# Two transformer layers on one core: value copies ahead of DMA issues, gates of two batches in one product, the experts inside the main program, and a new TensorE order

## Chip, cores and metric

The kernel runs on 1 core of a Trainium2 chip. The metric is the device time of one execution in microseconds (us), as the median of several runs.

## What is computed

Input x has 4 batches of 1024 tokens of 128 values (float32). The reference, cut to its core:

```python
x = x + attn0(layernorm(x), W_qkv, W_out)          # causal, 16 heads of 8
x = x + real(ifft(fft(layernorm(x)) @ w)) + bias   # one 128x128 matrix in effect
x = x + attn1(layernorm(x), Wq, Wk, Wv, Wu, bu)    # causal, 16 heads of 8, Wq/Wk/Wv shared by the heads
x = x + moe(layernorm(x))
# moe: g = gelu(xt @ wg1 + bg1); probs = softmax(g @ wg2)  (8 experts), the two largest kept;
#      h = gelu(xt @ w_in[e]); y = sum_e gates[:, e] * (h @ w_out[e])
```

## The kernel before

Each of the 2 layers x 4 batches x 4 head groups is a group, numbered n = 0 to 31 in that order. A group has these items, and each item has its part on several engines:

- `score` (18 per group, letter r in `LINES`): TensorE makes rows of scores in a ring of two pairs of PSUM banks, VectorE takes block maxima (L925).
- `shift` (H): VectorE turns the maxima into a shift, TensorE transposes it (L540), VectorE copies it out (L989), SyncE sends it by DMA into `q_rows` (L475). Only then can the units of the group run.
- `unit` (36 per group, u): TensorE makes scores again, transposed (L563), in three PSUM banks; ScalarE takes the exponential out of the bank into `probs` (L710); GpSimd masks the diagonal blocks (L852).
- `values` (12 per group, v): TensorE multiplies `probs` with the values (L586), four heads side by side in four column tiles of 32; `copy` (c) and `out` (O) bring the result back to rows.
- `rows` (w): SyncE loads the split queries and keys of group n from DRAM, 18 DMAs. `store` writes the splits to DRAM; a batch's stores must have landed before its rows are loaded.
- x: all work between the attentions: layer norms (`stats`, `rstd`, `norm`), transposes (`turn`, `turn_att`), projections, splits of queries and keys into three bfloat16 parts (`part` for batch 0, `split` on GpSimd for the others), output projection (`mix`), the Fourier layer (`ffn`), gates and logits of the experts.

The table `LINES`, written by a planner, has one letter per item; `whole_order` turns it into one list `ORDER`. Every engine walks through `ORDER` and does its own part of each item, so one list sets the order of all engines, the DMA queues of SyncE and ScalarE with them. Semaphores keep the data right.

At the start, ScalarE does the casts of batch 0 (L783, L787), issues the stores of the first four heads of the keys (L386), waits until these stores have landed, issues half of the row loads of group 0 (L376, L380), issues the stores of the other twelve heads of the keys (L386 again), and after that copies the values of batch 0 out of PSUM (L710). GpSimd fills both row blocks of `k_rows` with ones in two long memsets (L815) before anything else needs it.

At the end, a second program (`experts`, its own block, L1075 on) does the mixture of experts. For each batch and expert, TensorE makes `hidden` (L1096: 4 products of 512 columns), ScalarE a Gelu (L1131), TensorE the second product (L1109: 16 of 128 columns), and VectorE adds it to x with the gate as factor (L1191). It begins when all four batches have their logits (L700), and VectorE computes the gates of all four batches at once (L1164 to L1183). The gates and logits of a batch are items of `ORDER`: per batch two products of 512 columns (L692), two Gelus, eight products of 8 columns (L700), one copy.

Of the kernel before, what the change touches and what calls it, by code (L numbers as in the profile page):

```python
# [5 lines left out]
FP32 = mybir.dt.float32  # L6
# [87 lines left out]
def masks_before(n, pb):  # L94
# [19 lines left out]
    "xxxxxxxxxxxxxxxxxxxxxxwwwxxxxxxxxxxxxxxxxxrxxxxxxxrrrrrrrrrrrrrrrrrrrHrrr",  # L114
    "uuuruxxuruuruvuuxvuvruruxuvcruuruvruxruurvuruxrxuruxxuruvHuxxruruvuruxxruuvruruxxruwr",
    "uuvuruvruuvcruuurvuOuruuxxvvruuuvcxrurxuuvruuxxxxxuvururuvuuuuvuuuuvuuuwxvvvHxcrrxO",
    "uruxruuruuruvxururuxruuvxuvruruxxuruvcurxxruuvruruxxxxxuxrurvuuuvxHuurruvuruuvruuuwr",
    "uruvuruuvruuruvcuruurvuOuruuvvruuuvcruruuvruuurvuurvuuuvHururuuvruuuwr",
    "uruvuvruruuvcruuurvuOuruuvvruxruuvcruurxvruruuvuruuxxuuuvuHuruvuuurvuruuwr",
    "uuvuruvruuuvcrrxuuuvOuruuruuvrxuuvruuvcruuurxvruxruuruvuruxruvxuHuuvruruuvruw",  # L120
    "uuvruvruuuvcruruuvOuruuvvruuuvcruruuvruruuvruuuruvruxxuuuHvuruuuvuruuwrvvx",
    "uruuvcruuruOuuruvrxuruuvuruvruuxvcrxuruvruxxruuvruruxruuurvuxHuuvrxuruxxuruvruuxrxuw",
    "urvuvruruxxruurvcxrxuuOuuruvruuvxxruvruuuvcxrxruuuvurxuvHuxruruvuruxurvuruuruuruuvruwr",
    "uuvvruuuvcruuruvOuruuvruvuruuvcruuruvuruuxxuuuvuHuruvuuvxruuururuuruw",
    "uuruvrxuruuvuruvruuvcruuurvxOuxruruvuuvruxxruruvcuxxuuvuuHuvuruuvruuvrurxuuvruw",
    "uuruuruuruvrxuuvruuvcruuruvxOuruxruvuruvuruvcruxxruuvuruxHuuvruruxruuvruuuvruwr",
    "uuvrxuxxruruuvvruuxruuvcruuruvxOuruxxruuruvuruvuruvcruxxxxxxHuvxruruxuvruruxuvruruuvruruuwvr",
    "uuvuvruruuvcuruurvuOuruuvruuvruxxuuuvcHuruuvxuvruuruvruuuvrxuuruuruuruw",
    "uvrxuruxuvruvuruxrxuvcruuurvuOuruuvruuvruxxuuvcuHuruvuvxuruuvruuruvruuuvrxuruuw",
    "uruuruuruvuvrxuurxuvcruuruvOuruxxruvuruvruxruvcruxHuuvxruruxxuruvruxrxuuruvruruxxruuvruw",  # L130
    "uxxruruvxxuruuvvruuruvcrxuuuvOxuuHuvrurvxuxruurvcuurxvruuvruruuvruruuvruuuruvruuuwr",
    "uruvuvruuruvcruuuxxuuuvuHuOuuuvxvruruuvcuruurxvuruvurxuuvruruxruuurvruuvruw",
    "uxruvruvxuruuvcruuruvOuruuvuxxuuuvuHuvcruuuxvruuvruruuvxruuuvruuruuruvurxuwr",
    "uxuvruvuruxrxuvcruuurvuOuruxruruxurxuvuruvuxxHruvcruxxruurvuruxxruruxxxxxxruvrxuruuvruuvruuuwvr",
    "uruuvuvruruuvcuuuvHOuuurvvruxruuvcruurxvruuvruruuuruvruuuruvruuruuruvuruw",
    "uruvuvruruuvcxxuuuvuuHOuuvxuvruruuvcuruurxvuruvurxuurvuruxruruuvruuxruvruuuwr",
    "uruvuvruuruvcruuuvOuHuuvurruvuuruvcuruurvuruvuruuruvruruuvruuuruvruuuwr",
# [16 lines left out]
def preparation(layer, b):  # L154
# [16 lines left out]
    if (layer, b) == (0, 0):  # L171
        return steps + [q0, q1, k0, k1] + [("part", which, step) for step in range(4) for which in (0, 1)] + stores + [v0, v1]
# [189 lines left out]

NEWTON = 3
POLISH = 4 * NEWTON + 1
SEED_SCALE = 2.0 ** -65 / 1.485


def load_rows(m, engine, n, rows_loaded, tiles=(0, 1)):
# [900 lines left out]
```

## Time and profile before

| | |
|---|---|
| median of 3 runs | 1204.84 us (1204.25 to 1209.23) |
| the profiled execution, its own time | 1204.83 us |
| its span (first to last instruction in the trace) | 1203.1 us |
| TensorE (PE) busy | 1122.7 us, 93% of the span |
| VectorE (DVE) / ScalarE (ACT) / GpSimd (POOL) busy | 901.9 / 770.6 / 401.8 us |
| granted TensorE clock, mean over the span | 0.976 |

All times below are us from the start of the span. The stages in the trace: preparation of batch 0 and the first scores (0 to 75), groups 0 to 31 (75 to 948), end of the last batch's attention, its norm, gates and logits (948 to 971), experts (971 to 1203). A busy share is a mean over these; what an edit is worth is read in its own stage, from what ended the wait there.

### The profile page before, as it was taken

The page shows a single profiled execution, that of the slowest core. Times are in us where ns is not written, and L with a number is a line of the kernel's source. Part 1 is how long each engine was busy: PE and PEld are TensorE (multiplying, and loading weights), DVE is VectorE, ACT ScalarE, POOL GpSimd, SP SyncE. Part 2 cuts the span into 40 slices and gives each one's busy share as a digit, 9 for nine tenths or more (in the row PEclk, how much of TensorE's full clock was granted, in tenths as well). Part 3 has the DMA queues.
Part 4 walks back from the last instruction along what each step waited for, and adds up shares of the span by engine and source line. Part 5 has one row for each costly group of instructions (what it writes and reads, how often), then busy time and mean ns, then how long its engine had stood idle before and what let it go on. Part 6 is the DMA issues. An engine that isn't in the chain of part 4 may idle for free. (4 is left out here: it accounts for less than half of the span.)

```text
span 1203.1 us, 26830 instructions
## 1 busy us (share of the span) xinstructions
PE 1122.7 (93%) x9927; PEld 542.4 (45%) x9927; DVE 901.9 (75%) x1461; ACT 770.6 (64%) x1398; POOL 401.8 (33%) x667
## 2 busy tenths in 40 slices
PE   4579899999999999999999999999999799999997
PEld 2224343333444344434434434433343367777776
DVE  7689898988989899988998999998892262233233
ACT  3137687877777777777777787887878543223322
POOL 3405351526545545562573522242252000000000
PEclk9669999999999999999999999999999999999999
DMA  3412421111311021011113110111100000000000
GB/s 114 134 47 55 123 81 28 29 29 46 89 29 28 28 81 28 28 56 55 30 35 97 29 29 28 28 36 43 32 2 2 1 1 1 17 0 17 0 19 18
DMA packets 36120, 47.35 MB, mean 39 GB/s; under 512 B 8864, under 2 KB 16160, under 8 KB 36000
## 3 DMA queue, kind: packets, MB, share of 16 engines
q1 hardware_dynamic: 34716, 44.43, 13.0%
q8 instruction: 74, 1.21, 0.4%
q10 hardware_dynamic: 1284, 1.33, 0.4%
q14 instruction: 46, 0.38, 0.1%
HBM read 30.53 MB, written 14.68 MB: 38 GB/s over the span
## 5 line engine op out<-in xcount | busy, mean ns | idle before, releaser
L710 ACT ACTIVATE probs<-psum 128x512 f32<-128x512 f32 x1152 | 614.3, 604 | 205.5 <-PE psum L563 203.4
L925 DVE TENSOR_REDUCE block_max<-psum 128x8 f32<-128x1024 f32 x576 | 670.6, 1217 | 69.1 <-PE psum L531 65.8
L563 PE MATMUL psum<-q_rows,k_rows 50*128 50x512 bf16 (+3 forms) x1536 | 323.2, 328 | 16.8 <-ACT probs L710 11.1
L586 PE MATMUL psum<-probs,vg 128*32 128x512 f32 (+3 forms) x3072 | 327.1, 501 | 5.9 <-POOL probs L852 3.0
L852 POOL TENSOR_SCALAR_AFFINE_SELECT probs<-probs 128x512 f32<-128x512 f32 (+1 forms) x320 | 174.0, 548 | 433.6 <-ACT probs L710 430.5
L531 PE MATMUL psum<-k_rows,q_rows 48*128 48x128 bf16 (+2 forms) x2560 | 262.1, 266 | 12.5 <-DVE block_max L925 10.5
L531 PEld LDWEIGHTS psum<-k_rows,q_rows 48*128 48x128 bf16 x2560 | 116.1, 95 | 162.6 <-DVE block_max L925 79.4
L563 PEld LDWEIGHTS psum<-q_rows,k_rows 50*128 50x128 bf16 x1536 | 106.7, 94 | 171.6 <-ACT probs L710 126.0
L1191 DVE SCALAR_TENSOR_TENSOR x<-psum,probs,x 128x128 f32 x256 | 69.1, 343 | 144.4 <-PE psum L1109 144.0
L1131 ACT ACTIVATE probs<-psum 128x1024 f32<-128x1024 f32 x64 | 65.5, 1024 | 151.5 <-PE psum L1096 151.5
L1109 PEld LDWEIGHTS psum<-w_out,probs 128*128 128x128 f32 x1024 | 119.2, 192 | 14.8 <-issue 12.9
L1109 PE MATMUL psum<-w_out,probs 128*128 128x128 f32 x1024 | 119.3, 275 | 0.0
L1096 PE MATMUL psum<-v,w_in 128*128 (+1 forms) x256 | 116.8, 600 | 0.6 <-PEq L419 0.6
L586 PEld LDWEIGHTS psum<-probs,vg 128*32 128x32 f32 x3072 | 62.7, 108 | 107.7 <-issue 73.9
L528 PE MATMUL psum<-mask 64*128 64x512 bf16 (+1 forms) x512 | 73.7, 335 | 1.6 <-DVE block_max L925 1.3
L870 POOL TENSOR_SCALAR xn<-x,mv,rstd 128x128 f32<-128x128 f32 x88 | 69.2, 802 | 0.5
L1096 PEld LDWEIGHTS psum<-v,w_in 128*128 128x128 f32 x256 | 46.9, 193 | 48.1 <-issue 47.9
L1000 DVE RECIPROCAL rden<-psum 128x32 f32<-128x32 f32 x32 | 11.4, 355 | 49.2 <-PE psum L549 48.9
L528 PEld LDWEIGHTS psum<-mask 64*128 64x128 bf16 x512 | 20.8, 95 | 42.2 <-DVE block_max L925 23.3
L740 ACT ACTIVATE out_t<-psum 128x512 f32<-128x512 f32 x64 | 39.1, 611 | 0.0
L606 PE MATMUL psum<-xn_t,w 128*128 128x512 f32 x64 | 37.6, 690 | 0.0
L596 PE MATMUL psum<-const,xn 128*128 128x128 f32 x128 | 22.6, 304 | 15.1 <-ACT v L710 6.6
(111 smaller groups left out, 625.9 us busy)
## 6 DMA issues: line engine op xcount, KB each, us to landing
k_rows<-k_split SPq DMA_DIRECT2D x378, 32.0 KB
q_rows<-q_split SPq DMA_DIRECT2D x63, 96.0 KB
q_split<-parts SPq DMA_DIRECT2D x21, 256.0 KB
k_split<-parts SPq DMA_DIRECT2D x21, 256.0 KB
q_rows<-q_split SPq DMA_DIRECT2D x63, 64.0 KB
out<-x SPq DMA_DIRECT2D x4, 512.0 KB, 3.2
q_rows<-q_split SPq DMA_DIRECT2D x63, 32.0 KB
q_rows<-shift_t SPq DMA_DIRECT2D x64, 8.0 KB
```

The lines of the kernel that those rows point to most:

```text
L528: nc.tensor.matmul(blocks[:, :, upper], m.mask[tile, j, :], m.mask[tile, 2 + j, upper].unsqueeze(1).broadcast_to([ROW_TILE, 4, P - ROW_TIL ...
L531: done = nc.tensor.matmul(m.psum[:, bank, col:col + w], m.q_rows[rows_of(e, False), buf, pair, i * P:(i + 1) * P], m.k_rows[rows_of(e, Fal ...
L563: done = nc.tensor.matmul(m.psum[:, bank, col:col + w], m.k_rows[rows_of(e, True), buf, pair, kb * P:(kb + 1) * P], m.q_rows[rows_of(e, Tr ...
L586: done = nc.tensor.matmul(m.psum[32 * hh:32 * hh + 32, OUT_BANK, q0 % BANK:q0 % BANK + w], m.vg[:, n % 2, kb, hh, :], m.probs[:, (n * len( ...
L710: nc.scalar.activation(out, m.psum[rows, UNIT_AT[number % UNIT_DEPTH], 0:columns], function, **more).then_inc(bank_read, 1)
L852: nc.gpsimd.affine_select(out=tiles, in_=tiles, compare_op=ALU.is_ge, fill=0.0, base=0, pattern=pattern, channel_multiplier=-1).then_inc(m ...
L870: done = nc.gpsimd.tensor_scalar(m.xn[:, t, :], m.x[:, n, :], m.mv[:, n, 0:1], m.rstd[:, n:n + 1], ALU.subtract, ALU.mult)
L925: nc.vector.tensor_reduce(out, blocks, axis=AX.X, op=ALU.max).then_inc(ring_read, 1)
L1096: last = nc.tensor.matmul(m.psum[:, 2 * j + half, :], m.w_in[:, e % E, j * P:(j + 1) * P], m.xn_t_all[:, b + e // E, half * BANK:(half + 1 ...
L1109: last = nc.tensor.matmul(m.psum[:, bank + t // 4, (t % 4) * P:(t % 4 + 1) * P], m.hidden[:, 2 * (e % 2) + j, t * P:(t + 1) * P], m.w_out[ ...
L1131: nc.scalar.activation(m.hidden[:, 2 * (e % 2) + j, :], m.psum[:, 2 * j:2 * j + 2, :].rearrange("p a b -> p (a b)"), ACT.Gelu).then_inc(ge ...
L1191: last = nc.vector.scalar_tensor_tensor(xt[:, b, t, :], m.psum[:, bank + t // 4, (t % 4) * P:(t % 4 + 1) * P], top[:, b, t, e:e + 1], xt[: ...
```

## The change

- **Start, ScalarE.** In `preparation`, the two value projections stand ahead of the stores, so ScalarE copies the values before it issues the stores. The stores of the twelve other key heads go from ScalarE's queue to SyncE's.
- **Start, GpSimd.** The ones in `k_rows` are written per head group: group 0 first, groups 1 to 3 after the norm of batch 0. SyncE waits for them ahead of `rows` 1 to 3.
- **Gates.** The gates of batches 0 and 1 are one product in four column tiles of 32 (batch 2: two tiles), with one Gelu of 128 (64) partitions; the logits contract over all of these partitions, four products instead of eight per batch. `bg1` and `wg2` are laid out four times, by 8 small DMAs on SyncE behind `rows` 4, in place of 2 at the start on ScalarE.
- **Experts.** They stand in the same program. The gates of batches 0 to 2 are computed first (three quarters of the elements), and experts 0 to 7 of batch 0 begin when the last `mix` has been added. Transposes, gate and logits of batch 3 (`LATE`) are put between experts 2 to 5 of batch 0, in the bank pair of the next expert; its gates are computed after expert 7.
- **Order.** All of `LINES` is new. The number of items is the same but for gates, logits and the last two transposes.

```diff
 LINES = (
...
-    "uruvuvruuruvcruuuvOuHuuvurruvuuruvcuruurvuruvuruuruvruruuvruuuruvruuuwr",
...
+    "uruuvurvuruuvcruuruvOuruuvvruuuvcruruuvruuxxuuuvuHuruvuuuvruruuvuruuwr",
...
     if (layer, b) == (0, 0):
-        return steps + [q0, q1, k0, k1] + [("part", which, step) for step in range(4) for which in (0, 1)] + stores + [v0, v1]
+        return steps + [q0, q1, k0, k1] + [("part", which, step) for step in range(4) for which in (0, 1)] + [v0, v1] + stores
...
-    last = mixing(1, B - 1)
-    hidden = [[("gate", b, 0), ("gate", b, 1)] for b in range(B)]
-    logits = [("logits", b) for b in range(B)]
-    steps += hidden[0] + last[:7] + [logits[0]] + hidden[1] + [logits[1]] + hidden[2] + last[7:]
-    steps += [logits[2]] + hidden[3] + [logits[3]]
+    last = mixing(1, B - 1)[:-2]
+    steps += [("gate", 0), ("gate", 1)] + last[:2] + [("logits", 0), ("logits", 1)] + last[2:]
...
@@ SyncE
-                        sp.wait_ge(m.own, 5)
+                        sp.wait_ge(m.own, OWN_FIRST)
                         load_rows(m, sp, 0, rows_loaded, (0,))
-                        first_stores(m, sp, 0, slice(GH, HEADS), stored)
+                        for which in (0, 1):
+                            first_stores(m, sp, which, slice(GH, HEADS), stored)
...
                     if n == GROUPS:
+                        for c in range(4):
+                            rows = slice(G * c, G * (c + 1))
+                            sp.dma_start(m.bg1[rows, :], dram["L1_ffn_bg1"].rearrange("(g a) -> g a", a=1)).then_inc(m.late_loaded, 16)
+                            sp.dma_start(m.wg2[rows, E * c:E * (c + 1)], dram["L1_ffn_wg2"]).then_inc(m.late_loaded, 16)
                         sp.dma_start(m.w_in[:, :, :], dram["L1_ffn_w_in"].rearrange("e d h -> d e h")).then_inc(m.late_loaded, 16)
...
@@ TensorE
+            def gate_hidden(batches, bank):
+                for c in range(2 * len(batches)):
+                    done = nc.tensor.matmul(m.psum[G * c:G * (c + 1), bank, :], m.wg1[:, :],
+                                            m.xn_t_all[:, batches[c // 2], c % 2 * BANK:(c % 2 + 1) * BANK],
+                                            start=True, stop=True, tile_position=(0, G * c))
+                return done
...
+            pe.wait_ge(bank_read, past(len(UNIT_AT_ORDER)))
+            pe.wait_ge(out_copied, past(2 * GROUPS_ALL))
+            pe.wait_ge(ring_read, past(len(RING)))
+            pe.wait_ge(m.late_loaded, LATE_LOADS)
+            for j in range(HJ):
+                hidden_half(0, 0, j)
+            for e in range(E):
+                if e == LATE_TURN:
...
+                hidden(0, e + 1)
...
+                if e > 1:
+                    pe.wait_ge(mixed, past(e - 1))
+                expert(0, e)
...
@@ ScalarE
                     load_rows(m, act, 0, rows_loaded, (1,))
-                    first_stores(m, act, 1, slice(GH, HEADS), stored)
...
@@ GpSimd
-            for e in (0, 1):
-                nc.gpsimd.memset(k_words[ROW_TILE * e + 32:ROW_TILE * (e + 1), :], TWO_ONES).then_inc(m.own, 1)
...
+            ones_rows(0)
+            pool.wait_ge(normalised, past(2))
+            for g in range(1, GROUPS):
+                pool.wait_ge(m.own, OWN_FIRST + 2 * (g - 1))
+                ones_rows(g)
...
@@ VectorE
+            move_logits(0, LATE, 0)
+            pick_gates(0, LATE, 0, 1)
+            dve.wait_ge(gates_made, past(1))
+            for e in range(E):
+                if e > 0:
+                    dve.wait_ge(mixed, past(e))
+                combine(0, e)
+                if e == LATE_LOGITS:
+                    dve.wait_ge(late_read, past(4))
+                    move_logits(LATE, B, 9)
+            pick_gates(LATE, B, 1, 10)
```

How the rows of the engines move, at three places. ScalarE at the start, before, from the last casts of batch 0 (`parts`) to the transposes of batch 1 (`xn_t`):

```order
L787 ACTIVATE parts<-qk 128x1024 x2
L386 DMA k_split<-parts 4x8x1024 x3
L376 DMA q_rows<-q_split 24x2x1024
L376 DMA q_rows<-q_split 16x2x1024
L376 DMA q_rows<-q_split 8x2x1024
L380 DMA k_rows<-k_split 8x2x1024 x6
L386 DMA k_split<-parts 12x8x1024 x3
L710 ACTIVATE v<-psum 128x512 x2
L710 ACTIVATE xn_t<-psum 128x512 x2
```

and of the change (line numbers are those of the changed kernel):

```order
L896 ACTIVATE parts<-qk 128x1024 x2
L816 ACTIVATE v<-psum 128x512 x2
L393 DMA k_split<-parts 4x8x1024 x3
L383 DMA q_rows<-q_split 24x2x1024
L383 DMA q_rows<-q_split 16x2x1024
L383 DMA q_rows<-q_split 8x2x1024
L387 DMA k_rows<-k_split 8x2x1024 x6
L816 ACTIVATE xn_t<-psum 128x512 x2
```

The two value copies went ahead of all issues, and the three stores of twelve heads left this queue, so that the copies for the transposes of batch 1 follow the row loads at once.

TensorE at the end, before, from the last `out` to the first `hidden` of the experts (L692 gates, L700 logits, L617 `mix`, L596 transposes):

```order
L549 MATMUL psum<-const,out_t 128x128 x8
L596 MATMUL psum<-const,att 128x128 x8
L617 MATMUL psum<-w,raw 128x128 x8
L700 MATMUL psum<-wg,gate_g 128x8 x8
L692 MATMUL psum<-v,wg 32x512 x2
L700 MATMUL psum<-wg,gate_g 128x8 x8
L692 MATMUL psum<-v,wg 32x512 x2
L596 MATMUL psum<-const,xn 128x128 x8
L700 MATMUL psum<-wg,gate_g 128x8 x8
L692 MATMUL psum<-v,wg 32x512 x2
L700 MATMUL psum<-wg,gate_g 128x8 x8
```

and of the change, from the last `out` to the transposes of batch 3 (L655 logits, L640 `mix`, L745 `hidden`, L754 expert, L777 transposes):

```order
L572 MATMUL psum<-const,out_t 128x128 x8
L619 MATMUL psum<-const,att 128x128 x8
L655 MATMUL psum<-wg,gate_g 128x32 x4
L655 MATMUL psum<-wg,gate_g 128x16 x4
L640 MATMUL psum<-w,raw 128x128 x8
L745 MATMUL psum<-v,w_in 128x512 x8
L754 MATMUL psum<-w_out,probs 128x128 x16
L745 MATMUL psum<-v,w_in 128x512 x4
L754 MATMUL psum<-w_out,probs 128x128 x16
L745 MATMUL psum<-v,w_in 128x512 x4
L754 MATMUL psum<-w_out,probs 128x128 x16
L777 MATMUL psum<-const,xn 128x128 x8
```

Two logits products now stand ahead of `mix`, `hidden` follows `mix` directly, and what was between them is gone or stands behind expert 2.

TensorE at the last shift (of group 31), before, the shift's transpose (L540) and the first rows behind it (units are L563; six more rows of group 30 follow before the first unit of group 31):

```order
L540 MATMUL psum<-ident_bf,shift 64x128
L563 MATMUL psum<-q_rows,k_rows 128x512
L586 MATMUL psum<-probs,vg 32x512 x4
L563 MATMUL psum<-q_rows,k_rows 128x512 x3
L586 MATMUL psum<-probs,vg 32x512 x4
L563 MATMUL psum<-q_rows,k_rows 128x512 x4
L586 MATMUL psum<-probs,vg 32x512 x4
L563 MATMUL psum<-q_rows,k_rows 128x512
L563 MATMUL psum<-q_rows,k_rows 128x128
L563 MATMUL psum<-q_rows,k_rows 128x384
L563 MATMUL psum<-q_rows,k_rows 128x128
L563 MATMUL psum<-q_rows,k_rows 128x384
```

and of the change (the shift is L563 here, units L586, values L609; the row of 512 x2 is the first of group 31):

```order
L563 MATMUL psum<-ident_bf,shift 64x128
L609 MATMUL psum<-probs,vg 32x512 x4
L586 MATMUL psum<-q_rows,k_rows 128x128
L586 MATMUL psum<-q_rows,k_rows 128x384
L586 MATMUL psum<-q_rows,k_rows 128x256 x4
L586 MATMUL psum<-q_rows,k_rows 128x512 x2
```

The shift moved back towards the units that need it: one `values` item and three units lie between, where there were four `values` items and fifteen units.

## Rows read from the trace of the kernel before

**Rows 1.** Page, part 1: busy us, share of the span, instructions, by engine.

```profile
PE 1122.7 (93%) x9927; PEld 542.4 (45%) x9927; DVE 901.9 (75%) x1461; ACT 770.6 (64%) x1398; POOL 401.8 (33%) x667
```

**Rows 2.** Windows: length, busy PE, PEld, DVE, ACT, POOL; granted clock; DMA; GB/s.

```profile
695.60:720.20 24.60, 23.74 (x250) 9.35 (x249) 22.75 (x25) 19.55 (x39) 5.80 (x11) 1.00 0.12 34
...
960.00:980.00 20.00, 18.56 (x76) 10.09 (x76) 11.06 (x21) 10.82 (x16) 0.00 (x0) 0.91 0.00 1
```

**Rows 3.** Timeline of the start: start, us, engine, line, instruction [idle before].

```profile
3.13 7.06 POOL L815 MEMSET k_rows<- 32x4096 f32 x2
...
7.26 2.96 DVE L1036 TENSOR_SCALAR newton<-mv 128x8 f32<-128x8 f32 x1
...
16.52 1.65 DVE L1026 BATCH_NORM_STATS2 stats<-x 128x6 f32<-128x128 f32 x8 [0.29 <-DMA x<-in_L_attn_x]
...
23.37 2.36 DVE L1064 TENSOR_TENSOR qk<-qk,parts 128x1024 f32<-128x1024 f32 x2 [1.41 <-ACT parts L783]
...
24.63 2.19 ACT L787 ACTIVATE parts<-qk 128x1024 bf16<-128x1024 f32 x2 [0.34 <-DVE qk L1064]
...
28.17 2.00 ACTq L386 DMA_DIRECT2D k_split<-parts  x3
...
34.18 2.13 ACTq L380 DMA_DIRECT2D k_rows<-k_split  x6
...
36.35 2.72 ACTq L386 DMA_DIRECT2D k_split<-parts  x3
...
39.12 1.09 ACT L710 ACTIVATE v<-psum 128x512 f32<-128x512 f32 x2 [12.30 <-issue]
...
46.77 0.39 PE L531 MATMUL psum<-k_rows,q_rows 48*128 48x512 bf16 x2
```

**Rows 4.** Waits of SyncE's DMA queue, 0 to 100: total, times, longest.

```profile
SPq L376 <- DMA k_split<-parts: 9.0, 2, 5.2
```

**Rows 5.** Waits of PE, 95 to 943: total, times, longest.

```profile
PE psum L563 <- ACT probs L710: 11.1, 29, 0.6
...
PE psum L563 <- DMA q_rows<-shift_t: 2.3, 1, 2.3
```

**Rows 6.** Timeline of shifts and of SyncE's issues, as rows 3.

```profile
70.65 0.31 PE L540 MATMUL psum<-ident_bf,shift 128*64 128x128 bf16 x1 [1.42 <-DVE block_max L925]
...
74.66 1.03 PE L563 MATMUL psum<-q_rows,k_rows 50*128 50x512 bf16 x3 [0.34 <-DMA q_rows<-shift_t]
...
130.61 0.80 SPq L468 DMA_DIRECT2D w_out<-in_L_ffn_w_out  x1
135.02 1.49 SPq L475 DMA_DIRECT2D q_rows<-shift_t  x2
```

**Rows 7.** Timeline of the end of attention and the first experts, as rows 3.

```profile
952.16 2.05 PE L617 MATMUL psum<-w,raw 128*128 128x128 f32 x16 [0.80 <-ACT raw L710]
954.14 1.95 PE L700 MATMUL psum<-wg,gate_g 32*128 32x8 f32 x16
954.25 1.22 DVE L943 TENSOR_TENSOR x<-x,psum 128x1024 f32<-128x1024 f32 x1 [4.03 <-PE psum L617]
...
960.97 2.14 DVE L1054 TENSOR_SCALAR xn<-x,mv,rstd 128x128 f32<-128x128 f32 x8
...
970.87 8.80 PE L1096 MATMUL psum<-v,w_in 128*128 128x512 f32 x16 [0.57 <-PEq L419]
970.88 0.42 DVE L1164 TENSOR_REDUCE gate_col<-logits 128x32 f32<-128x256 f32 x1 [7.77 <-PEq L419]
...
979.51 3.73 PE L1109 MATMUL psum<-w_out,probs 128*128 128x128 f32 x32
...
983.08 3.60 PE L1096 MATMUL psum<-v,w_in 128*128 x8
...
985.38 0.43 DVE L1183 SCALAR_TENSOR_TENSOR probs<-probs 128x256 f32<-128x256 f32 x1
...
986.17 2.16 DVE L1191 SCALAR_TENSOR_TENSOR x<-psum,probs,x 128x128 f32 x8 [0.36 <-DVE probs L1183]
```

More of the change, by code:

```diff
@@ L694, in _ @@
                 elif kind == "logits":
[L695 to L697 removed]
+                    pe.wait_ge(bank_read, past(UNIT_AT_ORDER["gate", item[1]] + 1))
                     bank = unit_bank(item)
[L699 to L701 removed]
@@ new lines, in expert @@
+            def expert(b, e):
+                bank = 4 + 2 * (e % 2)
+                pe.wait_ge(gelu_done, past(GELUS * b + HJ * (e + 1)))
+                for t in range(TT):
+                    for j in range(HJ):
+                        done = nc.tensor.matmul(m.psum[:, bank + t // 4, (t % 4) * P:(t % 4 + 1) * P],
+                                                m.hidden[:, 2 * (e % 2) + j, t * P:(t + 1) * P], m.w_out[:, e, j, :],
+                                                start=(j == 0), stop=(j == HJ - 1))
+                done.then_inc(expert_made, 1)
@@ L704, in _, with one_batch @@
+            def one_batch(b, last):
+                for e in range(E):
+                    if not (last and e == E - 1):
+                        hidden(b, e + 1)
+                    pe.wait_ge(mixed, past(E * b + e - 1))
+                    expert(b, e)
+            with pe.Fori(1, B - 1) as b:
+                one_batch(b, False)
+            one_batch(B - 1, True)
         @block.scalar
@@ new lines, in gelu, with exponentials @@
+            def gelu(b, e):
+                for j in range(HJ):
+                    act.wait_ge(hidden_made, past(GELUS * b + HJ * e + j + 1))
+                    nc.scalar.activation(m.hidden[:, 2 * (e % 2) + j, :], m.psum[:, 2 * j:2 * j + 2, :].rearrange("p a b -> p (a b)"),
+                                         ACT.Gelu).then_inc(gelu_done, 1)
+            def exponentials(first, last, turn):
+                act.wait_ge(logits_moved, past(turn + 1))
+                cols = slice(first * TT * E, last * TT * E)
+                nc.scalar.activation(m.gate[:, 1, cols], m.gate[:, 0, cols], ACT.Exp).then_inc(gate_exp, 1)
@@ L808, in _, with one_batch, ones_rows @@
+            def one_batch(b, last):
+                for e in range(E):
+                    if not (last and e == E - 1):
+                        act.wait_ge(expert_made, past(E * b + e))
+                        gelu(b, e + 1)
+            with act.Fori(1, B - 1) as b:
+                one_batch(b, False)
+            one_batch(B - 1, True)
         @block.gpsimd
         def _(pool):
+            k_words = m.k_rows[:, :, :, :].rearrange("p g h t -> p g (h t)").bitcast(FP32)
+            def ones_rows(g):
+                for e in (0, 1):
+                    nc.gpsimd.memset(k_words[ROW_TILE * e + 32:ROW_TILE * (e + 1), g, :], TWO_ONES).then_inc(m.own, 1)
@@ L1071, in _ @@
                             further_weights()
[L1074 to L1100 removed]
+            xt = m.x[:, :, :].rearrange("p (b t) d -> p b t d", b=B)
```

360 lines of the change are left out of this document (192 added, 168 removed).

## Prediction, made before the changed kernel was run

> **What bounds the kernel now.** I read the page first: TensorE is busy for 93% of the span, VectorE for 75%, ScalarE for 64% [rows 1]. That is a mean over unlike stages, so next come windows by stage. In a group without work between the layers (695.60 to 720.20) TensorE is busy 23.74 of 24.60 us and VectorE 22.75 [rows 2]: two engines are nearly full, and a better order can win there only what both leave. In the window 960 to 980 VectorE has 11.06 of 20.00 and ScalarE 10.82, at a granted clock of 0.91, a mean of its levels of 1.2 and 2.4 GHz [rows 2]: a stretch in which engines wait for each other. The other such stretch is the start. So I read the timeline at both ends [rows 3, 7], then SyncE's waits [rows 4], then what TensorE waited for in the groups [rows 5], and last the way of one shift [rows 6].
>
> **Start: 4.3 us earlier.** Look at what stands in front of the two value copies on ScalarE: 12.30 us of idle time that the profile puts down to issue, and the copies at 39.12 [rows 3]. TensorE can't fill the banks of batch 1 before they are read. The copies are done at 39.12 + 1.09 = 40.21, the next work on ScalarE follows there, and the first scores at 46.77 [rows 3]. With the change the copies stand where ScalarE has nothing to do: its last cast ends at 24.63 + 2.19 = 26.82 and the first store is issued at 28.17 [rows 3], a hole of 1.35 for 1.09. The three stores that ended at 36.35 + 2.72 = 39.07 are gone from this queue, so ScalarE is free when the row loads are issued, 34.18 + 2.13 = 36.31 [rows 3]. That is 40.21 - 36.31 = 3.9 earlier for the transposes and projections of batch 1 and for the scores behind them.
>
> What could hold the scores instead is the landing of the row loads. The longest wait for stores of this kind was 5.2 [rows 4]; 36.31 + 5.2 = 41.5 is still ahead of 46.77 - 3.9 = 42.9. On SyncE the three stores cost 2.72 more, so the loads of group 1 come that much later; these are needed only after the 18 scores of group 0, and the shift that closes those is at 70.65 [rows 6], 24 us after the first score.
>
> The split memset: VectorE's small instruction at 7.26 took 2.96 and ended at 10.22, with GpSimd's long memsets, which end at 3.13 + 7.06 = 10.19 [rows 3]; I read that as VectorE held by GpSimd. With a quarter of the memset left there, that norm ends some 2.8 earlier. Little of it arrives: the statistics of batch 1 can't start before their data, at 16.52, and they stand ahead of the subtraction at 23.37, which waited only 1.41 for the casts [rows 3]. So at most 1.4 is won. The other six memsets (6/8 of 7.06 = 5.3) now begin after the norm; if they hold VectorE past 16.52 as the long ones held it, the same is lost again, and I take 1.4 as that bound too. I take 0.4 won. Start: 4.3, with bounds of 2.5 and 5.3.
>
> **The eight small loads: 1.5 us lost.** They are issued by SyncE behind the rows of group 4. SyncE is free at 130.61 + 0.80 = 131.41 and sends the next shift at 135.02 [rows 6], a slack of 3.6. An issue costs between 2.13 / 6 = 0.36 and 2.72 / 3 = 0.91 [rows 3], eight of them 2.9 to 7.3: between nothing and 3.7 late, and TensorE's longest wait for such a shift was 2.3 already [rows 5]. I take 1.5, since the cheaper price belongs to the smaller transfers.
>
> **The order: 3 us won, the most uncertain term.** Products, exponentials and reductions are the same in number. I counted in the list of items, from the first unit of group 3 to that of group 30, where three units stand side by side: 76 times before, 54 times now. Three units fill all three banks, and the third waits for ScalarE; recorded waits of this kind sum to 11.1 in 29 times, 0.38 each [rows 5]. Twenty-two fewer are worth between 0 and 8.4; I take 4. Against it stands the shift. From its transpose at 70.65 to the units that need it at 74.66 pass 4.0 [rows 6]: VectorE copies, SyncE issues, the data lands. In the new list most shifts stand 9 to 25 TensorE items ahead of their units, in layer 1 of before 19 to 45; group 31's has only one `values` item and three units in between. I take 1 lost. Bounds: a group's slack on VectorE is 24.60 - 22.75 = 1.85 [rows 2], 50 over 27 groups, of which an order can get a part (I take 15); and a loss of 10 if a third of a us is added to each group.
>
> **End: 12 us earlier.** Before, the last sum of attention is done at 954.25 + 1.22 = 955.47, yet the experts begin at 970.87 [rows 7]: norm, transposes, gates and logits of batch 3 lie between. With the change TensorE needs only that sum. Two logits products come ahead of `mix`, each half of 16 instructions that took 1.95, so 1.95, of which TensorE's wait of 0.80 there takes a part [rows 7]: 1.0 later. The experts begin at 956.5, 14.4 earlier. What has to be done of batch 3 now stands between experts: eight transposes (half of 16 instructions that took 2.05), a gate in two tiles (one to two products of 3.60 / 4 = 0.9), a logits product (1.0) [rows 7]: 3.0. The Gelus and copies for them lie under `hidden` products of 3.6 on ScalarE.
>
> VectorE's part is the point to check. After the sum, its norm ends 963.11 - 955.47 = 7.6 later; the gates took from 970.88 to 985.81, 14.9 for four batches, so 11.2 for three; the first combination takes 2.16 [rows 7]. It is done 21.0 after the sum. TensorE arrives at expert 2, which needs its banks, after four `hidden` and two experts of 3.5 each (983.08 - 979.51 = 3.57 for one), 21.1 after it. That just fits; I take 0.3 for a wait, and 3.7 if the gates keep their 14.9. Last, the first sixteen `hidden` instructions took 8.80 where twice 3.60 is the rule [rows 7], in the window with clock 0.91 [rows 2], after a stretch of scattered small products; I count half of these 1.6 as won. From 979.51 on TensorE does the same as before in steps of 7.0 for `hidden` and expert. End: 14.4 - 3.0 - 0.3 + 0.8 = 11.9, with bounds of 7.5 and 13.5.
>
> **The sum.** 4.3 - 1.5 + 3 + 12 = 17.8 against the profiled execution's 1204.83, of which its span is 1203.1; its time is that of the median, 1204.84. Forecast: 1187.0.
>
> **The rivals.** (1) *The row loads hold the first scores.* If their landing, not ScalarE, ends the wait, the 3.9 are lost: 1191. For it: all stores and loads share the DMA engines, and one wait of 5.2 was seen [rows 4]. Against it: 12.30 of idle time with issues in front [rows 3], and 1.4 us to spare in the sum above. The Trainium skill, "DMA: Bandwidth & Descriptors", section "Issuing engines are not separate DMA queues", says that DMAs of all engines run on the same 16 engines, and that issuing from several saves only issue time, usually small beside the DMA. By it this rival would be the rule; the trace disagrees so far, since here compute stands behind the issues in the same queue.
> (2) *The gates of three batches come late.* Then expert 2 waits 3.7 or more, and so do the Gelus behind ScalarE's wait for the exponentials: 1191 to 1195.
> (3) *The order gives more.* If 12 to 15 us of the slack that both full engines leave [rows 2] are found: 1176.
> (4) *The shifts come late, and the kernel is not faster.* If the way of 4.0 [rows 6] isn't covered by the shorter distances, each group waits at its first unit. A wait of 0.6 in 29 groups takes back 17.8; from 0.8 on the kernel is slower by over 0.5%, and 1.2 gives 1187 + 35 = 1222. For it: the distances fell, and group 31's is about 2 us. Against it: in groups 2 to 8 of before they are as short (5 to 22 items), and only one wait on a shift of 2.3 is recorded between 95 and 943 [rows 5].
>
> **How the numbers follow.** This kernel's runs tell about 0.5% (6 us) from no change: faster is below 1198.8, slower above 1210.9. Chances: forecast (1180 to 1194) 0.54, rival (1) 0.10, rival (2) 0.08, rival (3) 0.16, rival (4) 0.12, of which 0.03 land still under 1198.8, 0.05 within 0.5% and 0.04 above. Faster 0.54 + 0.10 + 0.08 + 0.16 + 0.03 = 0.91; I leave 0.02 for the late terms adding up, so 0.89, 0.07, 0.04. For the range I leave out the fastest part of (3) and most of (4): 1173 to 1199.
>
> **What would show it.** Start: value copies at about 26.9, transposes' copies at 36 and first scores near 42.5; no instruction of 3 us on VectorE at 7. Small loads: a shift issued later than its copy near 130, and a longer wait for it. Order: groups without extra work at or below 24.6; waits of TensorE for shifts under 1 us each. End: first `hidden` 1 us after the last sum, no gap over 0.5 at expert 2, steps of 7.0 after it. The prediction is wrong if the time between the first unit (74.66) and the last `out` (948) grows, or if TensorE stands still among the experts of batch 0.

## The result, and the profile after

The changed kernel takes 1177.78 us (median of 4 runs, 1175.91 to 1178.32), the kernel before beside it 1207.03 (4 runs, 1204.25 to 1209.82): ratio 0.9755, 95% interval 0.9724 to 0.9786. Its profiled execution took 1177.62 us with a span of 1175.9, so 27.2 us less than the one of before. Predicted were 1187.0, 17.8 less.

The page of the changed kernel, part 1, which answers to [rows 1]:

```profile
PE 1107.9 (94%) x9887; PEld 536.5 (46%) x9887; DVE 897.6 (76%) x1472; ACT 770.1 (65%) x1395; POOL 404.0 (34%) x674
```

The work is the same but for the gates; 14.8 of the 27.2 us are time in which TensorE no longer counts as busy. Busy shares alone would not have told that: where matmuls overlap, the time counts once.

The two lists can be compared stage by stage. At three places, and at the ends, both have issued the same items, whatever their order was: where 99, 350 and 1113 of the 1152 units have gone. (At 99 the old list has one shift more, at 350 one score more ahead of the next unit.) The table takes the start of the exponential of the next unit on ScalarE (L710 before, L816 after), in us:

| | before | after | difference |
|---|---|---|---|
| start to first exponential | 75.3 | 71.6 | -3.7 |
| first to unit 99 (groups 0 to 2) | 87.1 | 86.9 | -0.2 |
| unit 99 to 350 (to group 9) | 185.4 | 186.7 | +1.3 |
| unit 350 to 1113 (to group 30) | 572.9 | 559.1 | -13.8 |
| unit 1113 to the last | 23.9 | 24.1 | +0.2 |
| last exponential to the end | 258.6 | 247.5 | -11.1 |

**Start.** The timeline of the changed kernel, answering to [rows 3]:

```profile
7.17 0.17 DVE L1205 TENSOR_SCALAR newton<-mv 128x8 f32<-128x8 f32 x1
...
23.63 2.19 ACT L896 ACTIVATE parts<-qk 128x1024 bf16<-128x1024 f32 x2 [2.21 <-DVE qk L1233]
...
25.73 1.07 ACT L816 ACTIVATE v<-psum 128x512 f32<-128x512 f32 x2
...
33.38 2.07 ACTq L387 DMA_DIRECT2D k_rows<-k_split  x6
...
35.54 1.08 ACT L816 ACTIVATE xn_t<-psum 128x512 f32<-128x512 f32 x2 [8.75 <-issue]
...
43.09 0.39 PE L554 MATMUL psum<-k_rows,q_rows 48*128 48x512 bf16 x2
```

The value copies stand at 25.73 in place of 39.12, directly behind the last cast. The transposes' copies follow the end of the row issues (33.38 + 2.07 = 35.45) at 35.54, and the first score comes at 43.09, 3.7 earlier. The instruction that took 2.96 at 7.26 takes 0.17.

**Group 2.** SyncE's queue with the shift of this group (L1158 copies it, L492 sends it, L586 is the unit that needs it), answering to [rows 6]:

```profile
125.72 0.42 SPq L483 DMA_DIRECT2D wg<-in_L_ffn_wg  x1
...
126.18 0.42 SPq L484 DMA_DIRECT2D w_in<-in_L_ffn_w_in  x1
...
126.81 0.80 SPq L485 DMA_DIRECT2D w_out<-in_L_ffn_w_out  x1
...
129.21 0.22 DVE L1158 COPY shift_t<-psum 64x128 bf16<-64x128 bf16 x1
...
129.46 3.05 SPq L492 DMA_DIRECT2D q_rows<-shift_t  x2
...
136.18 0.39 PE L586 MATMUL psum<-q_rows,k_rows 50*128 50x512 bf16 x2 [3.46 <-DMA q_rows<-shift_t]
```

The shift is issued on time: 129.21 + 0.22 = 129.43, and 129.46. But the unit that needs it goes 6.7 us later, after a wait of 3.46 for this transfer. The forecast looked at the issue, and the loss is behind it.

**TensorE's waits in the groups**, 95 to 928, answering to [rows 5] (total, times, longest):

```profile
PE psum L586 <- DMA q_rows<-shift_t: 7.1, 9, 3.5
PE psum L586 <- ACT probs L816: 3.2, 7, 0.5
```

The waits for ScalarE fell from 11.1 to 3.2, those for the shift rose from 2.3 to 7.1, of which 3.46 is the one above.

**End.** The timeline, answering to [rows 7] (L640 `mix`, L745 `hidden`, L754 expert, L777 late transposes, L647 late gate, L655 late logits):

```profile
939.04 1.22 DVE L1112 TENSOR_TENSOR x<-x,psum 128x1024 f32<-128x1024 f32 x1 [4.97 <-PE psum L640]
...
940.52 7.10 PE L745 MATMUL psum<-v,w_in 128*128 128x512 f32 x16 [1.51 <-DVE x L1112]
...
945.77 2.14 DVE L1223 TENSOR_SCALAR xn<-x,mv,rstd 128x128 f32<-128x128 f32 x8
...
950.00 0.36 ACT L926 ACTIVATE probs<-probs 128x192 f32<-128x192 f32 x1
950.39 0.35 DVE L1267 TENSOR_REDUCE gate_col<-probs 128x24 f32<-128x192 f32 x1 [1.82 <-ACT probs L926]
...
962.95 3.84 PE L754 MATMUL psum<-w_out,probs 128*128 128x128 f32 x32 [1.31 <-DVE x L1294]
...
966.62 1.04 PE L777 MATMUL psum<-const,xn 128*128 128x128 f32 x8
...
974.60 1.05 PE L647 MATMUL psum<-v,wg 128*32 128x512 f32 x4
...
982.78 1.06 PE L655 MATMUL psum<-wg,gate_g 64*128 64x16 f32 x8
```

The experts begin 0.3 us behind the last sum (939.04 + 1.22 = 940.26), 30.4 earlier than before on the clock of the trace, 14.2 earlier counted from the last exponential. The items of batch 3 among them take 1.04 + 1.05 + 1.06 = 3.2, and expert 2 waits 1.31.

### The profile page after: what moved, and what is told of

Read it like the earlier page. It is cut to its first block, busy times and chain, and to the rows that moved or that the text cites. A ratio compares the mean times of both kernels' runs of the same rounds, so it can differ in the third digit from the quotient of the medians.

```text
span 1175.9 us, 26579 instructions
## 1 busy us (share of the span) xinstructions
PE 1107.9 (94%) x9887; PEld 536.5 (46%) x9887; DVE 897.6 (76%) x1472; ACT 770.1 (65%) x1395; POOL 404.0 (34%) x674
## 4 chain that ended last, share of the span: by engine, by line
PE 77%; DVE 9%; ACT 4%; DMA 3%; issue 3%; POOL 2%; SPq 1%; ACTq 0%; DVEq 0%; POOLq 0%
PE psum L609 21%; PE psum L586 13%; PE psum L554 11%; PE psum L754 9%; PE psum L745 9%; DVE block_max L1094 5%; PE psum L551 3%; ACT probs L816 3%; PE psum L572 3%; PE psum L629 3%; PE psum L619 2%; PE psum L640 2%; DMA q_rows<-shift_t 2%; PE psum L632 1%; DMA x<-in_L_attn_x 1%
## 5 line engine op out<-in xcount | busy, mean ns | idle before, releaser
L816 ACT ACTIVATE probs<-psum 128x512 f32<-128x512 f32 x1152 | 616.0, 603 | 188.6 <-PE psum L586 186.3
L586 PE MATMUL psum<-q_rows,k_rows 50*128 50x512 bf16 (+3 forms) x1536 | 322.7, 329 | 13.0 <-DMA q_rows<-shift_t 7.5
L609 PE MATMUL psum<-probs,vg 128*32 128x512 f32 (+3 forms) x3072 | 326.5, 500 | 6.0 <-ACT out_t L849 2.5
L554 PE MATMUL psum<-k_rows,q_rows 48*128 48x128 bf16 (+2 forms) x2560 | 265.9, 267 | 12.8 <-DVE block_max L1094 10.3
L586 PEld LDWEIGHTS psum<-q_rows,k_rows 50*128 50x128 bf16 x1536 | 104.1, 95 | 182.7 <-ACT probs L816 132.5
L1294 DVE SCALAR_TENSOR_TENSOR x<-psum,probs,x 128x128 f32 (+1 forms) x256 | 69.1, 343 | 137.5 <-PE psum L754 137.4
L754 PEld LDWEIGHTS psum<-w_out,probs 128*128 128x128 f32 x1024 | 119.1, 192 | 16.5 <-issue 14.1
L754 PE MATMUL psum<-w_out,probs 128*128 128x128 f32 x1024 | 119.4, 275 | 1.3 <-DVE x L1294 1.3
L745 PE MATMUL psum<-v,w_in 128*128 128x512 f32 (+1 forms) x256 | 115.3, 594 | 1.5 <-DVE x L1112 1.5
L609 PEld LDWEIGHTS psum<-probs,vg 128*32 128x32 f32 x3072 | 62.6, 108 | 109.6 <-issue 66.9
L551 PE MATMUL psum<-mask 64*128 64x512 bf16 (+1 forms) x512 | 77.3, 336 | 1.0 <-DVE block_max L1094 1.0
L745 PEld LDWEIGHTS psum<-v,w_in 128*128 128x128 f32 x256 | 46.2, 190 | 48.9 <-issue 48.4
L572 PE MATMUL psum<-const,out_t 128*128 128x128 f32 x256 | 35.3, 282 | 1.9 <-DVE block_max L1094 0.8
```

Source lines behind the costliest of these rows:

```text
L551: nc.tensor.matmul(blocks[:, :, upper], m.mask[tile, j, :], m.mask[tile, 2 + j, upper].unsqueeze(1).broadcast_to([ROW_TILE, 4, P - ROW_TIL ...
L554: done = nc.tensor.matmul(m.psum[:, bank, col:col + w], m.q_rows[rows_of(e, False), buf, pair, i * P:(i + 1) * P], m.k_rows[rows_of(e, Fal ...
L572: done = nc.tensor.transpose(m.psum[:, bank + t // 4, t % 4 * P:(t % 4 + 1) * P], m.out_t[:, n % 2, t * P:(t + 1) * P], ident)
L586: done = nc.tensor.matmul(m.psum[:, bank, col:col + w], m.k_rows[rows_of(e, True), buf, pair, kb * P:(kb + 1) * P], m.q_rows[rows_of(e, Tr ...
L609: done = nc.tensor.matmul(m.psum[32 * hh:32 * hh + 32, OUT_BANK, q0 % BANK:q0 % BANK + w], m.vg[:, n % 2, kb, hh, :], m.probs[:, (n * len( ...
L745: done = nc.tensor.matmul(m.psum[:, 2 * j + half, :], m.w_in[:, e % E, j * P:(j + 1) * P], m.xn_t_all[:, b + e // E, half * BANK:(half + 1 ...
```

## The experiments

The stages of the table above are used again, since each of them comes out within a few tenths of a us in most runs. What disturbs them is TensorE's clock, which falls to half for some us, at places that change in part from kernel to kernel; the windows show it, and (1 - granted clock) times the window is taken here as what it cost, an estimate. Of the stage from unit 350 to 1113 that leaves 569.5 of 572.9 in the kernel before (two falls), 555.7 of 559.1 in the changed one (two). Kernels with the old list bear it out: with one fall this stage takes 571.3 (old_order) and 571.6 (start_only), with two 572.9 and 573.3 (ones_only, values_and_stores). The mean granted clock is on record for every execution, so that executions can also be compared at the same clock.

**The start alone.**

```diff
-        return ... + stores + [v0, v1]
+        return ... + [v0, v1] + stores
...
-                        first_stores(m, sp, 0, slice(GH, HEADS), stored)
+                        for which in (0, 1):
+                            first_stores(m, sp, which, slice(GH, HEADS), stored)
...
-                    first_stores(m, act, 1, slice(GH, HEADS), stored)
...
+            ones_rows(0)
+            pool.wait_ge(normalised, past(2))
+            for g in range(1, GROUPS):
+                ones_rows(g)
```

Not shown are the first row of `LINES`, in which three `w` move behind six more steps, and SyncE's waits for the ones.

> The kernel before with only the start of the change: value copies ahead of the stores, the twelve-head stores of the keys on SyncE, the ones in four parts. Forecast's term: 4.3 us less (bounds 2.5 to 5.3), so a profiled execution of about 1200.5 us, first unit near 71. What the profile after suggests: 3.7 less (its first exponential came at 71.6 against 75.3). Rival (row loads hold the first scores): 0.4 to 1 less, 1204.

Measured: 1206.57 (10 runs), ratio 0.9982, 0.9959 to 1.0004. The first exponential came at 70.1, 5.2 earlier (the forecast's bound was 5.3). Some of that is the clock: in the eight kernels here with the whole new start it comes at 70.1 to 70.3 where the granted clock over 20 to 80 is 0.63, at 71.2 to 71.6 where it is 0.60, 71.0 in the mean; in the four with the start of before it comes at 74.7 to 75.7, mean 75.3. The difference of the means is the 4.3 of the forecast. But nothing is left at the end. Two windows show where most of it went, the first of this kernel, the second of the same work in the kernel before (length, busy PE, PEld, DVE, ACT, POOL, granted clock, DMA, GB/s):

```profile
135.40:145.00 9.60, 9.60 (x65) 4.32 (x62) 4.99 (x5) 5.02 (x10) 2.87 (x5) 0.52 0.01 2
```
```profile
140.60:150.20 9.60, 9.45 (x93) 3.73 (x91) 8.35 (x8) 8.02 (x15) 5.69 (x7) 1.00 0.01 2
```

TensorE did 65 instructions in place of 93 at a granted clock of 0.52, so nearly all at the 1.2 GHz level, from a wait of 2.1 for a shift on; in the kernel before the same wait of 2.3 had no such fall behind it. It took 3.8 us back in groups 0 to 2, and a slower clock at the end of attention 4.3 more (262.9 behind the last exponential, 258.6 before). At the same granted clock the gain is there: at 0.969 and 0.970, seven executions took 1205.45 to 1207.17, four of the kernel before beside them 1209.74 to 1211.31; at 0.976, one took 1200.90, three of before 1205.58 to 1205.85. So a start of 4 to 5 us is real and still did not move the median, since most executions had a lower clock than those of before.

**Its two halves.**

```diff
  values_and_stores: the first six changed lines above, without ones_rows
  ones_only: the last four changed lines alone
```

> The kernel before with the value copies ahead of the stores and the twelve-head stores on SyncE, the ones still in two long pieces. By the forecast 3.9 us earlier: first scores at 42.9, the first unit's exponential at 71.4. If the rows' landing holds the scores instead: 46 and 75.

Measured: 1202.58 in its one run. Copies at 26.52, transposes' copies at 36.22, first score at 42.93, first exponential at 71.4: 3.9 earlier (granted clock over 20 to 80: 0.69, before 0.64).

```profile
26.52 1.06 ACT L711 ACTIVATE v<-psum 128x512 f32<-128x512 f32 x2
...
34.05 2.06 ACTq L380 DMA_DIRECT2D k_rows<-k_split  x6
36.22 1.09 ACT L711 ACTIVATE xn_t<-psum 128x512 f32<-128x512 f32 x2 [8.63 <-issue]
...
42.93 0.39 PE L532 MATMUL psum<-k_rows,q_rows 48*128 48x512 bf16 x2
```

So rival (1) is out: the rows had landed. The shared DMA engines, of which the Trainium skill, "DMA: Bandwidth & Descriptors", section "Issuing engines are not separate DMA queues", speaks, are not touched by this; the issue time that it calls usually small relative to the DMA was worth 2.7 of the 3.9 us, because compute stood behind the issues in the same queue.

> The kernel before with only the ones written in parts. By the forecast 0.4 us earlier, at most 1.4; VectorE's small instruction at 7.26 falls from 2.96 to about 0.2 us. If the norm of batch 0 is on the path of the start: 2.8 earlier, the first exponential at 72.5.

Measured: 1208.50 in its one run, first exponential at 74.0, 1.3 earlier, so not 2.8. Whether the ones are worth the 0.4 taken or the bound of 1.4 one run doesn't tell: this mark lies between 74.7 and 75.7 in the kernels with the start of before.

**The order alone, and all but the order.**

```diff
+ order_only: the kernel before with LINES 1 to 31 of the change
+ old_order: the changed kernel with LINES 1 to 31 of before
```

> The kernel before with only the new list of items for groups 0 to 31 (start, gates and experts as before, no small loads behind row loads 4). Forecast's term: 3 us less, 1202. Rival (3), the order gives 12 to 15: 1190 to 1193. If the gain of the middle came from the start or the end and not from the list: 1204 to 1205.

Measured: 1190.49 (4 runs), ratio 0.9848, 0.9811 to 0.9886. By stages: -5.0 in groups 0 to 2 (82.1 against 87.1), +1.3 up to unit 350, -16.2 from there to unit 1113 (556.7; 555.0 without its fall of the clock, so -14.5 against 569.5). Rival (3), and more of it than it named. The total is less than this sum, since 3.8 went again between unit 1113 and the last, where the clock fell with the same items (first order_only, then the kernel before), and 1.6 at the end:

```profile
901.11:928.81 27.70, 23.27 (x155) 6.91 (x154) 0.78 (x2) 20.69 (x41) 6.03 (x12) 0.82 0.00 1
```
```profile
920.70:944.57 23.87, 19.77 (x155) 5.98 (x154) 0.78 (x2) 20.39 (x40) 6.02 (x12) 1.00 0.00 1
```

At the same granted clock (0.970) the three slower executions, 1190.38 to 1190.71, lie 19 below those of before, 1209.74 and 1209.85.

> The changed kernel with the old list of items for groups 0 to 31. Forecast: 3 us more than the changed kernel, 1181. Rival (3): 12 to 14 more, 1190 to 1192. Against the run of the start alone it gives the end: 12 us by the forecast.

Measured: 1197.47 (4 runs), ratio 0.9917, 0.9885 to 0.9950; 19.7 above the changed kernel. From group 3 on each group takes what it took before, mostly to 0.1 us; groups 0 to 2 take 92.8, 5.7 more than before. There TensorE waits 5.83 for the shift at 140.27 (2.28 before), and the granted clock is at half from 137 to 144. The wait grew by 3.5, about as with the new list; the rest goes with the clock, so the terms add up only to within such falls. The stretch behind the last exponential takes 251.6, in start_only, which has the old end, 262.9: 11.3 for the end, where the expectation has 12 (the clock, slower in start_only there, has a part in it).

**The late loads.**

```diff
- if n == GROUPS:        # late_later: all ten; small_later: the eight small ones alone
+ if n == GROUPS + 1:
```

> The changed kernel with all ten late loads (eight small ones, both expert weights) behind the row loads of group 5 instead of group 4. Forecast's view (eight issues make the shift of group 2 late): 1.5 us less, the wait of 3.46 us at 136 goes down to 2. View from the profile after (the shift is issued on time, at 129.46 right behind its copy, and lands 6.7 us later since its packets stand behind two megabytes of weights): the wait falls below 0.5, 3 us less, and the two issues of the shift take 1.3 instead of 3.05 us.

Measured: 1170.84 (4 runs), ratio 0.9699, 0.9667 to 0.9731, which is 7 us below the changed kernel. The wait of 3.46 is gone, none for this shift is listed any more, the two issues of the shift take 1.38, and groups 0 to 2 take 81.7 in place of 86.9. That is more than the 3 expected; besides, the stage from unit 350 to 1113 has no fall of the clock here (556.0 against 559.1), and the first exponential comes 1.3 earlier.

> The changed kernel with only the eight small loads behind the row loads of group 5; the two weight loads stay behind those of group 4. If the shift of group 2 lands when the weights have landed, 10.0 us after their first issue as in both kernels (130.00 to 140.07, 126.18 to 136.18): weights issued at about 122.5, shift landed at 132.5, the wait of 3.46 gone, 3 us less. If the weights themselves are the cost wherever they stand: the wait stays above 2.

Measured: 1171.09 in its one run, groups 0 to 2 in 82.2. The weights were where they had been:

```profile
122.67 0.41 SPq L485 DMA_DIRECT2D w_in<-in_L_ffn_w_in  x1
123.29 0.80 SPq L486 DMA_DIRECT2D w_out<-in_L_ffn_w_out  x1
...
129.27 0.22 DVE L1159 COPY shift_t<-psum 64x128 bf16<-64x128 bf16 x1
129.52 1.42 SPq L493 DMA_DIRECT2D q_rows<-shift_t  x2
...
132.79 0.10 PEld L587 LDWEIGHTS psum<-q_rows,k_rows 50*128 50x128 bf16 x2 [0.29 <-DMA q_rows<-shift_t]
```

The unit that needs the shift goes 132.79 - 122.67 = 10.1 us after the first weight's issue. It is 10.1 in the kernel before (130.00 to 140.07), 10.0 in the changed one (126.18 to 136.18), 10.0 with the old order (130.24 to 140.27), and 9.7 to 10.1 in the seven other kernels in which TensorE waits there, while the issue of the shift itself lies between 1.5 and 6.9 behind it. In the changed kernel the second weight load lands 9.7 us after its issue, at 136.5, about when the unit goes. What moves the shift's landing is the issue of the weights, and eight small issues of 0.46 had pushed that 3.5 us back (126.18 against 122.67). The Trainium skill, "DMA: Bandwidth & Descriptors", section "Queues, rings and completion order", says that SyncE has one queue, whose descriptors each DMA engine consumes in ring order, though a later one may finish its write first; these numbers agree with it. They do not show whether another engine's queue would have helped; that was not tried.

**The triples, from both sides.**

```diff
  fewer_triples, on the kernel before, 27 places in LINES:
- ...uuruvruruuvruuuruvruuuwr
+ ...uuruvruruuvruuruuvruuuwr
  more_triples, on the changed kernel, 26 places:
- uruuvurvuruuvcruuruvO...
+ uruuvurvuruuvcruuurvO...
```

> The kernel before; in 27 places of its list where three units are followed by a score item, that score goes ahead of the third unit. Three units side by side from group 3 to group 30: 76 before, 51 here, 54 in the new list. If the triples explain the new order, this alone gives most of its 16 us, and TensorE's waits of units for ScalarE fall from 11.1 to about 3. If they explain only the waits counted there: at most 25 x 0.38 = 9.5 less, by the forecast's half price 4.5. If a score moved forward only waits for its own bank instead: no change, 1205 to 1206.

Measured: 1208.45 (10 runs), ratio 1.0025, 1.0007 to 1.0043: not faster at all. TensorE's waits in this kernel, 95 to 948:

```profile
PE psum L563 <- ACT probs L710: 11.0, 29, 0.6
PE psum L531 <- DVE block_max L925: 4.8, 18, 0.4
```

The waits of units for ScalarE are what they were with the triples, 11.1 in 29 times [rows 5], and those of scores for VectorE rose from 1.4 to 4.8: a score that is moved forward finds its own bank pair still unread, and the unit behind it still comes too early. From unit 350 to 1113 it took 573.1 with one fall of the clock, 571.4 without, against 569.5.

> The changed kernel with 26 scores of groups 9 to 30 put behind a third unit instead of ahead of it: 80 triples where it has 54 (the kernel before has 76). If triples cost what the forecast took, 0.18 to 0.38 each: 5 to 10 us more, 1183 to 1188. If they are only a mark of a worse list and no cause: within 2 of 1178.

Measured: 1181.90 (4 runs), ratio 0.9793, 0.9769 to 0.9816, 4 above the changed kernel. The stage from unit 350 takes 561.3 with no fall of the clock in it, against 555.7: 5.6 for 26 triples, 0.2 each, and TensorE's waits of units for ScalarE in it are 4.3 in place of 0.7. The time lies between the two that were expected. In the new list a triple costs what the forecast took (4 / 22 = 0.18); in the old one its removal brings nothing.

**The waits for ScalarE, taken away one by one.**

```diff
  values_between, on the kernel before, 20 places in LINES:
- ...uuruvruruuvruuuruvruuuwr
+ ...uuruvruruuvruuururuuvuwr
```

> The kernel before; at 20 places between groups 3 and 30 where a unit waited 0.27 to 0.40 us for ScalarE, always the fifth unit (or the fourth) behind one values item, that values item is moved two units later, so that four products of TensorE come between these units. If the new list wins because its units come at ScalarE's pace: the 20 waits (6.4 us from unit 350 to unit 1112) go, 5 to 6 us less, 1199. If a wait taken away in one place only comes up on another engine, as with the triples: within 1.5 of 1205.

Measured: 1204.54 (10 runs), ratio 0.9993, 0.9975 to 1.0010. TensorE's waits from unit 350 to 1113, first of this kernel, then of the kernel before:

```profile
PE psum L531 <- DVE block_max L925: 4.1, 12, 0.7
...
PE psum L563 <- ACT probs L710: 1.3, 4, 0.5
```
```profile
PE psum L563 <- ACT probs L710: 6.4, 19, 0.5
PE psum L540 <- DVE shift L938: 1.4, 1, 1.4
PE psum L540 <- DVE block_max L925: 1.4, 1, 1.4
...
PE psum L531 <- DVE block_max L925: 0.6, 2, 0.4
```

The edit did what it was made for: 6.4 fell to 1.3. But 3.5 of the 5.1 came back as waits for VectorE, and the stage took 569.0, with no fall of the clock, 0.5 less than before's 569.5. The same stage in the kernel before and in order_only:

```profile
347.77:920.70 572.93, 556.74 (x5576) 230.47 (x5568) 509.68 (x667) 446.12 (x853) 256.50 (x462) 0.99 0.14 38
```
```profile
344.39:901.11 556.72, 547.62 (x5578) 227.31 (x5570) 507.97 (x668) 446.04 (x853) 257.41 (x462) 1.00 0.14 39
```

For the same items TensorE stood 16.2 us before and 9.1 with the new list, and counted as busy 9.1 less (some 2 of these are a fall of the clock). VectorE's idle time went from 63.3 to 48.8. Counted from first exponential to first exponential, the shortest groups from group 9 on take 23.8 us in the kernel before and in the changed one; the longest fell from 32.8 to 30.2.

**Later shifts.**

```diff
  shift_later, on the changed kernel, the H of groups 8 to 27 four TensorE items later:
- ...ruuxxuuuvuHuruvuuuvruruuvuruuwr
+ ...ruuxxuuuvuuruvHuuuvruruuvuruuwr
```

> The changed kernel with the shift of groups 8 to 27 moved four TensorE items later (leads of 13 to 26 items become 8 to 22). The eight tightest (8 to 10 items left, about 0.35 us each in a group of 24.8 us and 70 items, so 2.8 to 3.5 us) no longer cover the way of 4.0: waits of 0.5 to 1.2 each, 4 to 10 us more in all, 1182 to 1188, with waits for the shift listed in groups 8, 12, 13, 17, 18, 22, 23 and 27 (rival (4) of the prediction in small). If the shift has slack that the list does not need: no change, 1178.

Measured: 1199.54 (10 runs), ratio 0.9954, 0.9937 to 0.9972: 21.8 above the changed kernel, twice the most expected. Its waits in these groups, 297 to 848:

```profile
PE psum L554 <- DVE block_max L1094: 9.7, 16, 1.3
PE psum L586 <- DMA q_rows<-shift_t: 5.7, 11, 1.2
PE psum L563 <- DVE block_max L1094: 2.7, 3, 0.9
```

The waits of units for the shift rose by 5.0 (0.7 in the changed kernel there), as expected, and in seven of the eight groups that were named (0.54 to 1.23 each; not in 27). The larger part was not foreseen: scores waited 9.7 for VectorE (0.9). A shift takes banks of the same ring as the scores and a place in VectorE's queue; that its place there is the cause is argued, not shown. Rival (4) was no idle fear: four items cost 1.1 us per group, and its 0.6 would have taken back 17.8.

**All that had shown itself.**

```diff
-                    if n == GROUPS:
+                    if n == GROUPS + 1:
...
             gelu(0, 0)
+            exponentials(0, LATE, 0)
...
+                    if (s, b) == (3, LATE):
+                        move_logits(0, LATE, 0)
...
-  ...uuuvuuuuHvuuu
+  ...uuuvuuHuuvuuu
```

> The changed kernel with all ten late loads behind the row loads of group 5, the exponentials of the gates ahead of the second pair of Gelus with the subtraction of the maxima ahead of the last norm, and the shift of group 31 two units earlier. Late loads: 3.3 less (with the clock that falls after the wait, up to 5). Expert 2: its wait of 1.31 gone. Last shift: its wait of 1.26 down to 0.5, and no fall of the clock behind it. 1169 to 1173.

Measured: 1170.28 (5 runs), ratio 0.9708, 0.9688 to 0.9728, about late_later's time. The wait at expert 2 is gone, and the stretch behind the last exponential takes 245.9 in place of 247.5. The last shift's wait went from 1.26 to 0.93 only, not to 0.5. It beats the changed kernel by 7.5 us, nearly all of it by the late loads.

## Why the prediction was right, and where it was not

- **Start**, forecast 4.3: 3.7 in the profiled execution, 4.3 in the mean over the kernels. The steps held (copies 25.73, transposes' copies 35.54, scores 43.09). The halves were 3.9 and 1.3 in one run each; that the ones were taken too low is not shown.
- **Small loads**, forecast 1.5 lost: 4.7 lost in groups 0 to 2 (86.9 against 82.2). The step that failed is "a slack of 3.6" for SyncE: the shift was issued on time. It was the two weight loads behind the small ones that started 3.5 later, and the shift lands with them; TensorE's wait grew by 3.2, and the clock, at half from 136.6 to 140.0 behind it, took some 1.7.
- **Order**, forecast 3 won: 17.5 (5.0 - 1.3 + 13.8), the term that was mis-sized, and above its own bound of 15. The step is "I counted ... three units side by side ... I take 4". The waits for ScalarE fell by 7.9 of at most 8.4, but not for the reason given: with a third of its triples gone the old list still has 29 waits and waits as long as before, so it was not standing side by side that made units wait, and with most of the waits themselves gone from unit 350 on it gains 0.5 there, since VectorE, the other engine that is nearly full, then makes TensorE wait. In the new list a triple does cost 0.2, which would be 4 to 5 us for the 22.
- **What the order did besides.** Not counted at all were TensorE's waits at the shift's transpose (4.1 before, none after) and the time that TensorE counts as busy, which gives 7 of the 14 us from unit 350 on (556.7 to 549.5). By the starts and ends of the single matmuls in this stage (the ends are modelled), units run with no other kind of product beside them for 81.7 us in the kernel before and 73.8 in order_only, and beside scores (and their masks) alone for 105.3 and 109.9: more units lie beside scores. fewer_triples (81.6 and 105.3) and values_between (82.3 and 103.5) have nothing of this, more_triples (73.7 and 109.9) has all of it. Which feature of the new list does it stays open. The places of the shifts, which count for 1.1 us per group in shift_later, were not moved in the old list: that rival is untested. What is shown is that it is the list, that neither fewer triples nor other places of `values` bring it about in the old one, and that it used up slack of both full engines, as rival (3) has it.
- **The shift's lead**, forecast 1 lost, inside the order's term: waits for shifts apart from group 2 rose by 3.6, the longest, of group 31, 1.26, where the prediction wanted each under 1. Counted in letters of `LINES` without x and w, the leads are 3 to 22 in the new list and 19 to 51 in layer 1 of the old one, not quite the 9 to 25 and 19 to 45 of the prediction; no term hangs on this.
- **End**, forecast 11.9: 11.1. The experts start 14.2 earlier behind the last exponential (12.1 in place of 26.3; forecast 14.4); the late items took 3.2 (forecast 3.0) and the wait at expert 2 1.3 (0.3), since VectorE's gates took 12.9 (947.84 to 960.70) in place of the 11.2 taken, with 1.82 of waiting for ScalarE's exponential in them where before had 0.82. By the prediction's own sign, that TensorE must not stand still among the experts of batch 0, this step was wrong. The first sixteen `hidden` took 7.10 in place of 8.80, 1.7 less where 0.8 was counted: the clock of 0.91 over 960 to 980 [rows 2] is 1.00 over 940.5 to 960.5 here.
- The sum was off by 9.4: 14.5 on the order, 3.2 the other way on the loads, the rest on start and end. The time lies in the range given and outside the 1180 to 1194 of the likeliest case: rival (3), less a dearer group 2. Start and end came out near their terms by the steps that were given; that the range holds the time is owed to rival (3), which was given a chance of 0.16, not to the order's term.

## What to carry to other kernels

When two engines are nearly full, do not price a new order by the waits of one of them: take these waits away in a copy of the old list, and see whether the other engine gives them back. A small transfer that the critical path needs must be compared with what stands ahead of it in its queue by landing, not by issue. An early gain can be lost to a clock that falls behind the next standstill, so compare stages with the same work, with the granted clock beside them, and whole executions at the same granted clock.

## What the runs showed of the hardware

TensorE's granted clock fell to the 1.2 GHz level in the middle of busy stretches, and in part not at the same items from kernel to kernel: behind a wait of 2.1 it was 0.52 over 9.6 us in one kernel, behind one of 2.3 at the same items 1.00 in another. In the kernel before it was 0.72 from 355 to 360, where TensorE had not stood longer than 0.31 us since 335; six of the seven kernels with the old list have a fall at this place, some 6 us behind unit 350, the seventh (values_between) none. By the estimate above, a fall cost 1.7 to 5 us, as much as the smaller edits here.

VectorE's small instructions were slow beside GpSimd's memsets a second time, as in [rows 3]. In ones_only two of them took 0.82 and 0.96 while the six later memsets ran (12.77 + 6.34 = 19.11), where the next took 0.17:

```profile
12.77 6.34 POOL L816 MEMSET k_rows<- 32x1024 f32 x6 [7.32 <-DVE xn L1064]
...
17.32 0.82 DVE L1046 TENSOR_SCALAR newton<-mv 128x8 f32<-128x8 f32 x1
18.17 0.96 DVE L1048 TENSOR_SCALAR seed<-newton 128x8 int32<-128x8 int32 x1
19.17 0.17 DVE L405 TENSOR_SCALAR newton<-newton 128x8 f32<-128x8 f32 x1
```
